# Rows of the experts gathered and normalized inside the second attention, its q and k inverse roots on GpSimd, its output bias added to the residual

### Which function is being tuned?

```python
x = _layernorm(x + _L0_ffn_ref(x, ...), axis=-1)
x = _layernorm(x + _L1_attn_ref(x, ...), axis=-1)

def _L0_ffn_ref(...):
    ...
    shared = jax.nn.silu(x @ w_gate.T) * (x @ w_up.T) @ w_down.T
    out = shared + expert_out.sum(axis=0)      # one expert for each row

def _L1_attn_ref(x, qkv_w, proj_w, proj_b, q_norm_w, k_norm_w):   # 16 heads of 8
    qkv = (x @ qkv_w.T).reshape(B, N, 3, H, Dh)
    q, k, v = (qkv[:, :, 0], qkv[:, :, 1], qkv[:, :, 2])
    q = _rmsnorm(q, q_norm_w)                  # w * (h * rsqrt(mean(h * h) + EPS))
    k = _rmsnorm(k, k_norm_w)
    attn = jnp.einsum('bnhd,bmhd->bhnm', q * scale, k)
    attn = jax.nn.softmax(attn, axis=-1)
    out = jnp.einsum('bhnm,bmhd->bnhd', attn, v).reshape(B, N, C)
    return out @ proj_w.T + proj_b
```

### What does the change do?

`collect` goes. Its work is done for each sequence in the second attention, three steps ahead of its columns: GpSimd copies the two tiles' indices, starts the two indirect DMAs (four steps ahead), adds the rows to x_all; VectorE takes mean and variance; GpSimd makes the inverse root with a power; VectorE normalizes into x; GpSimd writes x plus the output bias to x_all as the residual. The bias, now held in all 128 partitions, is no longer added by two matmuls with a row of ones. Of the inverse roots of q and k VectorE keeps the first guess, and the three Newton steps, four operations each, are on GpSimd. The four steps ahead of sequence 0 have the same form.

```diff
-def collect(nc, m, a):
...
         x = sb("x", [P, WIN, D])
+        y_rows, total, at = sb("y_rows", [P, 2, WIN, D]), sb("total", [P, WIN, D]), sb("at", [P, 2, WIN], I32)
+        stats_in, mv_in, rs_in = sb("stats_in", [P, WIN, 6]), sb("mv_in", [P, WIN, 2]), sb("rs_in", [P, WIN])
+        three_halves = sb("three_halves", [P, 2 * HEADS * WIN])
...
-        MAX_STEPS, NORM_STEPS = 4, 14
+        rows_in = [sem("rows_in0"), sem("rows_in1")]
+        at_ok, total_ok, stats_in_ok, var_in_ok, chain_in, rs_in_ok, x_kept, gate_in = (
+            sem(w) for w in ("at_ok", "total_ok", "stats_in_ok", "var_in_ok", "chain_in", "rs_in_ok", "x_kept", "gate_in"))
+        ss_ok, qk_rs_ok, chain_r = sem("ss_ok"), sem("qk_rs_ok"), sem("chain_r")
+        MAX_STEPS, NORM_STEPS = 4, 4
         TURN_AT = 15
+        STATS_AT, NORM_AT = 1, 9
...
-                        pe.matmul(b_y[:, w, :], oT[:, w * P:(w + 1) * P], m.proj[:], start=True, stop=False)
-                        k = pe.matmul(b_y[:, w, :], m.ones_row[:], m.proj_b[:], start=False, stop=True)
+                        k = pe.matmul(b_y[:, w, :], oT[:, w * P:(w + 1) * P], m.proj[:], start=True, stop=True)
...
+                def gather(b, p):
+                    n = times(g, b, WIN)
+                    wait(g, at_ok, b)
+                    g.sem_inc(gate_in, 1)
+                    g.tensor_copy(at[:, p, :], m.slot[:, bass.ds(n, WIN)]).then_inc(at_ok, 1)
+                    g.wait_ge(at_ok, b + 1)
+                    g.sem_inc(gate_in, 1)
+                    for w in range(WIN):
+                        g.indirect_dma_start(y_rows[:, p, w, :], None, a["sorted_y"],
+                                             bass.IndirectOffsetOnAxis(ap=at[:, p, w:w + 1], axis=0)).then_inc(rows_in[p], 16)
+                def add_rows(b, p):
+                    g.wait_ge(rows_in[p], times(g, b, 16) - 16 * p + 32)
+                    wait(g, x_ok, b)
+                    g.tensor_tensor(total[:], m.x_all[:, bass.ds(times(g, b, WIN), WIN), :], y_rows[:, p], ALU.add).then_inc(total_ok, 1)
+                def deviation_in(b):
+                    g.wait_ge(var_in_ok, b + 1)
+                    g.tensor_tensor(rs_in[:], mv_in[:, :, 1], m.ln_eps[:, 0:WIN], ALU.add).then_inc(chain_in, 1)
+                    g.wait_ge(chain_in, b + 1)
+                    g.tensor_tensor(rs_in[:], rs_in[:], m.half2[:, 0:WIN], ALU.pow).then_inc(rs_in_ok, 1)
+                def keep_x(b):
+                    g.wait_ge(x_ok, b + 1)
+                    g.sem_inc(gate_in, 1)
+                    g.tensor_tensor(m.x_all[:, bass.ds(times(g, b, WIN), WIN), :], x[:], across(m.proj_b[:], WIN), ALU.add).then_inc(x_kept, 1)
+                def qk_deviation(b):
+                    norm = Chain(g, chain_r, times(g, b, 3 * 4 - 1))
+                    g.wait_ge(ss_ok, b + 1)
+                    wait(g, n_ok, b)
+                    for k in range(3):
+                        norm(g.tensor_tensor(t[:], rs[:], rs[:], ALU.mult))
+                        norm(g.tensor_tensor(t[:], t[:], ss[:], ALU.mult))
+                        norm(g.tensor_tensor(t[:], t[:], three_halves[:], ALU.add))
+                        last = g.tensor_tensor(rs[:], rs[:], t[:], ALU.mult)
+                        if k < 2:
+                            norm(last)
+                    last.then_inc(qk_rs_ok, 1)
                 def step(b, p, with_columns, with_rows, with_parts, with_x, with_out):
+                    if with_x:
+                        add_rows(b + 3, 1 - p)
+                        if not isinstance(b, int) or b + 4 < SEQS:
+                            gather(b + 4, p)
+                    if with_parts:
+                        qk_deviation(b + 2)
+                    if with_x:
+                        deviation_in(b + 3)
+                        keep_x(b + 3)
...
+                gather(0, 0)
...
+                def statistics_in(b):
+                    v.wait_ge(total_ok, b + 1)
+                    for w in range(WIN):
+                        k = v.bn_stats(stats_in[:, w, :], total[:, w, :])
+                    k.then_inc(stats_in_ok, 1)
+                def moments_in(b):
+                    v.wait_ge(stats_in_ok, b + 1)
+                    wait(v, rs_in_ok, b)
+                    v.sem_inc(gate, 1)
+                    for w in range(WIN):
+                        k = v.bn_aggr(mv_in[:, w, :], stats_in[:, w, :])
+                    k.then_inc(var_in_ok, 1)
+                def layernorm_in(b):
+                    v.wait_ge(rs_in_ok, b + 1)
                     wait(v, xT_ps, b)
-                    v.tensor_scalar(x[:], m.x_all[:, bass.ds(b * WIN, WIN), :], 1.0, None, ALU.mult).then_inc(x_ok, 1)
+                    wait(v, x_kept, b)
+                    for w in range(WIN):
+                        k = v.tensor_scalar(x[:, w, :], total[:, w, :], mv_in[:, w, 0:1], rs_in[:, w:w + 1], ALU.subtract, ALU.mult)
+                    k.then_inc(x_ok, 1)
...
                     v.wait_ge(y_ps, b + 1)
+                    v.wait_ge(x_kept, b + 1)
...
-                        if with_x and h == 1:
-                            fetch(b + 3)
+                        if with_x and h == STATS_AT:
+                            statistics_in(b + 3)
+                        if with_x and h == STATS_AT + 1:
+                            moments_in(b + 3)
+                        if with_x and h == NORM_AT:
+                            layernorm_in(b + 3)
...
-                        if with_parts and h == 3:
-                            rsqrt_guess(v, norm, rs[:], ss[:], t[:])
-                        if with_parts and h in (4, 5, 7):
-                            rsqrt_newton(v, norm, rs[:], ss[:], t[:])
+                            norm(v.tensor_scalar(t[:].bitcast(I32), ss[:].bitcast(I32), 1, None, ALU.logical_shift_right))
+                            v.tensor_scalar(ss[:], ss[:], -0.5, None, ALU.mult)
+                            v.tensor_scalar(rs[:].bitcast(I32), t[:].bitcast(I32), -1.0, float(0x5F3759DF), ALU.mult, ALU.add).then_inc(ss_ok, 1)
                         if with_parts and h == 8:
+                            v.wait_ge(qk_rs_ok, b + 3)
...
-            collect(nc, m, a)
         if upto >= 3:
-            qk_norm_attention(nc, m)
+            qk_norm_attention(nc, m, a)
```

More of the change, by code:

```diff
@@ L150, in _ @@
                 chain = Chain(v, v_chain)
-                v.memset(m.ones_f[:], 1.0)
                 v.memset(m.sel_rows[:], 0.0)
@@ L1171, in rsqrt_newton, with qk_norm_attention @@
     chain(v.scalar_tensor_tensor(out=y, in0=t, scalar=1.5, in1=y, op0=ALU.add, op1=ALU.mult))
-def qk_norm_attention(nc, m):
+def qk_norm_attention(nc, m, a):
     with ExitStack() as ctx:
@@ L1309, in turn_max @@
                     pe.wait_ge(parts_ok, times(pe, b, 2) + (half + 1))
-                    wait(pe, set_ok, 3)
+                    wait(pe, set_ok, 4)
                     if half == 0:
@@ L1537, in _ @@
                 v.memset(max_parts[:], 0.0).then_inc(set_ok, 1)
-                v.wait_ge(set_ok, 3)
-                def fetch(b):
+                v.memset(three_halves[:], 1.5).then_inc(set_ok, 1)
+                v.wait_ge(set_ok, 4)
+                def statistics_in(b):
[12 more added lines that the diff above has]
+                    v.wait_ge(rs_in_ok, b + 1)
                     wait(v, xT_ps, b)
-                    v.tensor_scalar(x[:], m.x_all[:, bass.ds(b * WIN, WIN), :], 1.0, None, ALU.mult).then_inc(x_ok, 1)
+                    wait(v, x_kept, b)
+                    for w in range(WIN):
+                        k = v.tensor_scalar(x[:, w, :], total[:, w, :], mv_in[:, w, 0:1], rs_in[:, w:w + 1], ALU.subtract, ALU.mult)
+                    k.then_inc(x_ok, 1)
                 def normalize(b):
@@ L1964, in build @@
         m.causal, m.ones_b, m.upper_b = sb("causal", [P, P], BF16), sb("ones_b", [P, P], BF16), sb("upper_b", [P, P], BF16)
-        m.ones_f = sb("ones_f", [1, P])
         m.iota_e, m.iota_p = sb("iota_e", [P, EXPERTS]), sb("iota_p", [P, 1])
@@ L1971, in build @@
         m.router, m.sh_gate_up, m.sh_down = sb("router", [P, EXPERTS]), sb("sh_gate_up", [P, 2 * F]), sb("sh_down", [P, 2, D])
-        m.qkv, m.proj, m.proj_b = sb("qkv", [P, 3 * D]), sb("proj", [P, D]), sb("proj_b", [1, D])
+        m.qkv, m.proj, m.proj_b = sb("qkv", [P, 3 * D]), sb("proj", [P, D]), sb("proj_b", [P, D])
         m.ff_gate_up, m.ff_down = sb("ff_gate_up", [P, 2 * FF]), sb("ff_down", [P, 3, D])
@@ L1984, in build @@
         m.slot = sb("slot", [P, TILES], I32)
-        m.ones_row = m.ones_f[0:1, :]
         m.late_in = ctx.enter_context(nc.semaphore("late_in"))
@@ L2027, in lay_out @@
         "sh_down_T": c(i["L0_ffn_w_down"].T),
-        "qkv_T": c(i["L1_attn_qkv_w"].T), "proj_T": c(i["L1_attn_proj_w"].T), "proj_b": c(i["L1_attn_proj_b"].reshape(1, D)),
+        "qkv_T": c(i["L1_attn_qkv_w"].T), "proj_T": c(i["L1_attn_proj_w"].T), "proj_b": rows(i["L1_attn_proj_b"]),
```

### Where does the old version spend its time?

How to read it: one execution, slowest core, us unless ns; L and a number is a source line. 1 busy time by engine, 2 the same in 40 slices (tenths; PEclk the granted TensorE clock), 3 DMA queues, 4 the chain that set the end, 5 groups by cost and what they waited for, 6 DMA issues and landing times. The chain is left out here.

```text
span 2672.4 us, 57613 instructions
## 1 busy us (share of the span) xinstructions
PE 2289.7 (86%) x16845; PEld 1567.3 (59%) x16845; DVE 2079.9 (78%) x5250; ACT 1590.3 (60%) x4296; POOL 909.5 (34%) x1283
## 2 busy tenths in 40 slices
PE   2999999999999999989796049999999999966665
PEld 1777777777777777767464025555555555534444
DVE  6788888888888888756453668888888888859997
ACT  2666666666666666644232337777777777744444
POOL 2444444444444444457113701111111111125665
PEclk9999999999999999989898559999999999988988
DMA  7200000000000000001221100000000000000000
GB/s 226 63 1 0 0 0 0 0 0 0 0 0 0 0 0 0 0 20 40 72 74 54 53 1 2 0 0 0 0 0 0 0 0 0 1 1 14 14 16 20
DMA packets 49405, 44.83 MB, mean 17 GB/s; under 512 B 6513, under 2 KB 40370, under 8 KB 49330
## 3 DMA queue, kind: packets, MB, share of 16 engines
q1 hardware_dynamic: 42114, 29.59, 3.8%
q0 software_dynamic: 6016, 13.64, 1.7%
q10 hardware_dynamic: 1200, 0.67, 0.1%
HBM read 23.96 MB, written 19.92 MB: 16 GB/s over the span
## 5 line engine op out<-in xcount | busy, mean ns | idle before, releaser
L485 POOL TENSOR_TENSOR a_probs<-a_probs,a_rden 128x256 f32<-128x256 f32 (+1 forms) x512 | 412.1, 826 | 642.0 <-DVE a_rden L525 642.0
L446 ACT ACTIVATE a_probs<-a_masked,a_nmax 128x128 f32<-128x128 f32 (+1 forms) x1024 | 450.5, 448 | 1.2 <-DVE a_nmax L519 1.2
L1618 DVE TENSOR_REDUCE q_nmax<-ps 128x2 f32<-128x512 f32 x512 | 348.2, 689 | 49.9 <-PE ps L1304 37.2
L514 DVE TENSOR_TENSOR a_masked<-ps,a_mask 128x768 f32<-128x768 f32 x256 | 245.1, 957 | 155.9 <-PE ps L364 137.6
L1459 ACT ACTIVATE gate_up<-ps 128x512 f32<-128x512 f32 x512 | 298.6, 609 | 98.3 <-PE ps L1329 93.2
L432 ACT ACTIVATE a_qkT<-ps 128x512 f32<-128x512 f32 x256 | 153.0, 598 | 324.4 <-PE ps L354 324.4
L519 DVE TENSOR_REDUCE a_nmax<-a_masked 128x2 f32<-128x256 f32 (+1 forms) x512 | 259.1, 548 | 8.9
L1496 POOL TENSOR_TENSOR q_qn<-q_qn,q_q_stack 128x256 f32<-128x256 f32 x64 | 43.0, 672 | 579.4 <-ACT q_q_stack L1433 579.4
L364 PE MATMUL ps<-a_qkT 64*128 64x128 f32 (+1 forms) x2048 | 237.2, 350 | 1.4 <-ACT a_qkT L432 1.4
L388 PE MATMUL ps<-a_pT,pool_a 128*64 128x256 f32 (+1 forms) x2048 | 223.0, 338 | 1.7 <-DVE a_pT L531 1.2
L1304 PE MATMUL ps<-pool_a 128*128 128x256 bf16 x1024 | 200.3, 278 | 22.7 <-DVE pool_a L1577 10.0
(11 more groups left out here) (279 smaller groups left out, 4764.9 us busy)
## 6 DMA issues: line engine op xcount, KB each, us to landing
sorted_x<-pool_a SPq DMA_DIRECT2D x5, 1024.0 KB, 9.6
e_x<-sorted_x SPq DMA_DIRECT2D x80, 64.0 KB, 1.8
sorted_y<-e_y POOLq DMA_DIRECT2D x40, 128.0 KB, 2.2
gate_up<-in_gate_up SPq DMA_DIRECT2D x1, 4096.0 KB, 14.0
out<-f_o SPq DMA_DIRECT2D x32, 128.0 KB, 1.8
sorted_x<-b_rows,slot POOLq DMA_INDIRECT x64
sorted_x<-pool_a SPq DMA_DIRECT2D x16, 64.0 KB, 1.5
pool_a<-sorted_y,slot POOLq DMA_INDIRECT x64, 2.5
```

The costliest lines, as they stand in the source:

```text
L446: e = act.activation(probs[:, c % 2, g, part], masked[:, c % 2, g, part], ACT.Exp, bias=nmax[:, c % 2, w, g:g + 1], accum_out=den[:, c % 2 ...
L485: g.tensor_tensor(part, part, spread(rden[:, c % 2, w, :], (w + 1) * P), ALU.mult).then_inc(p_ok, 1)
L514: v.tensor_tensor(masked[:, c % 2], b_s[:, :, 0:COLS], across(row, 2), ALU.add).then_inc(masked_ok, 1)
L1618: v.tensor_reduce(nmax[:, :, h], b_rows[h % 2].rearrange("p (w t) -> p w t", w=WIN), AX.X, ALU.max, negate=True).then_inc(max_ok, 1)
```

### What were the times without the change?

| what | us |
|---|---|
| time, median of 3 runs (2668.81 to 2672.75) | 2669.43 |
| profiled execution: time | 2674.1 |
| profiled execution: span | 2672.4 |
| busy in the span: PE, DVE, ACT, POOL | 2289.7, 2079.9, 1590.3, 909.5 |
| `collect`, from its first gather (1455.90) to the first memset of the second attention (1548.45) | 92.6 |
| first tile of x of the second attention | at 1554.49 |
| one step of the second attention's loop: line 1594 goes from 1658.4 to 2267.3 in 25 steps, so 608.9 / 25 | 24.36 |

### What was expected?

GpSimd's serial gathers set the stretch before the second attention; TensorE and VectorE share the loop's limit. 2669 - 90 (start) - 18 (loop) + 7 (steps before it) = 2568 us, expected between 2540 and 2598; faster with 0.96.

### Faster or slower?

New time over old: 0.9627, so faster.

The changed kernel takes 2572.45 us (median of 4 runs, 2570.19 to 2573.21) where the kernel before takes 2670.55 us (4 runs, 2668.81 to 2672.75): 98.1 us less, a ratio of 0.9627 with a 95% interval of 0.9615 to 0.9639. The two profiled executions have spans of 2569.9 and 2672.4 us, so they differ by 102.5 us.

| stretch | before, us | after, us | difference |
|---|---|---|---|
| start to the experts' last store (code all but untouched) | 1449.1 | 1445.7 | -3.4 |
| last store to the first x of the second attention | 105.4 | 16.2 | -89.2 |
| first x to the first output add | 80.0 | 82.9 | +2.9 |
| first to last output add, 31 steps | 732.9 | 714.3 | -18.6 |
| last output add to the end | 305.0 | 310.8 | +5.8 |

The account below looks back on a forecast made before the run.

Parts of the forecast that it names:

- The start of the attention: From the experts' last store to the second attention's first x: first x at 1464 in place of 1554.5, 90 us less.
- TensorE and VectorE share the limit of the loop: Second attention's loop: PE busy 180 and VectorE 173 of 196 us, so both share the limit and wait for each other.
- 0.6 us a step, 18 us in all: Gain in the second attention's loop, from a step of 24.4 us, with some of the relief lost in stalls.
- the 2.6 us: Per loop step, VectorE loses nine Newton operations and the copy of x, with gaps; 1.4 us comes back.
- GpSimd's chain of 4 to 5 us has to end before slot 8. It fits.: Each loop step: GpSimd takes about 10 us more, including twelve small operations in a chain, and has room for it.
- the way by which the kernel was said to become slower: GpSimd's list becomes each step's longest chain, holding x, q, k over 3.2 us in 32 steps: 2680 us; slower 0.03.
- Stalls of small VectorE operations beside GpSimd: In the loop, a small VectorE operation beside GpSimd averages 337 ns against 166, so some gain goes in stalls.
- 7 us for the steps ahead of the loop: Charge of 7 us for longer chains in the three steps before the second attention's loop.

### Why was the prediction right, and where it was off?

The kernel took 2572 us where 2568 us were forecast. The main cause of the measured outcome is the removed stage: it kept TensorE idle for 105.4 us between the experts' last store and the attention's first x, and 16.2 us are left. With the fused gather and normalization as the only change the kernel took 2597.9 us, 76 us less than the kernel before beside it (2674.0 us); with the separate stage put back into the changed kernel it took 2634.1 us, 61.6 us more than without it.

- **The start of the attention, forecast at 90 us.** Right: 89.2 us. The first tile of x was expected some 8 us behind the first gather; it came 9.0 us behind it (1452.9 to 1461.9).
- **TensorE and VectorE share the limit of the loop.** Right, and shown: putting the bias matmuls back on TensorE cost 19.3 us, putting the Newton steps back on VectorE cost 23.1 us, and both together 25.4 us. Each was worth less than its own length, because the other engine or GpSimd then ended last.
- **0.6 us a step, 18 us in all.** Right in size: 0.52 us a step, 18.6 us between the first and the last output add. But two parts under it were off, and so the size is in part luck. VectorE's busy time fell by 0.53 us a step and not by 1.2 us: what it lost was 2.24 us of busy time (the 2.6 us had counted gaps), what it got 1.50 us, and 0.21 us were stalls. And the step that failed was "it fits", the next point; with a shorter chain the loop gained 1.14 us a step, nearly twice the forecast.
- **"GpSimd's chain of 4 to 5 us has to end before slot 8. It fits."** The chain's length was right, 4.6 us, but it did not fit. It can only start when VectorE has the first guess, behind the fourth of a step's 16 row maxima (1704.38 us in one step), and VectorE reaches the normalizing in slot 8 at 1708.77, while the chain ends at 1709.15: VectorE waits 0.53 us a step on average. With two Newton steps in place of three, the last refinement left out, the kernel took 2548.8 us, 23.7 us less, and a step 23.22 us instead of 23.84 us. GpSimd's added work as such was 8.1 us a step where 10 us were forecast; its room was enough, its chain too long. So the way by which the kernel was said to become slower, GpSimd's list as the longest chain of a step, was at work, at 0.6 us and not at the 3.2 us that it would have needed.
- **Stalls of small VectorE operations beside GpSimd.** They came, on another instruction: VectorE's casts of 16 elements rose from 196 to 333 ns on average, and the subtraction that was at 337 ns fell to 167 ns. Four casts and two subtractions a step make 0.2 us more.
- **7 us for the steps ahead of the loop.** Too much by 4 us: 2.9 us measured. This and the next point nearly cancel, which is luck.
- **Not in the sum.** The feed-forward starts 4.4 us later behind the attention than before, 5.6 us after GpSimd's last operation in place of 1.2 us. Its cause is open. The five kernels with gathers in the attention's loop have this gap and the three without do not; two gathers at the attention's start, in a kernel with the separate stage, left it at 1.2 us in one run.

### What carries over to other kernels?

A stage that leaves the busiest engine idle is worth most of its length when its work can be done piece by piece, a few steps ahead, in the pipeline behind it: here 89 us were gained for 27 us elsewhere, most of them as 0.7 us in each step of the loop. As the only change it was worth 76 us. When work goes to a slower engine because that has room, don't count its busy time but follow its chain: from the operation that releases it to the slot where its result is due. And when two engines share a limit, what an operation costs depends on its slot, and two reliefs do not add (19.3 and 23.1 us alone, 25.4 us together); judge them by what ends last in the slot, not by an engine's busy share.

### What did the runs show of the hardware?

GpSimd was busy 11.2 of 23.84 us a step and still on the critical path: an operation on 128x64 floats took 0.29 to 0.32 us there and started every 0.39 us in a chain, where VectorE, in the kernel before, took 0.17 to 0.23 us for the operations of a Newton step and started one every 0.26 us.

A VectorE cast or subtraction with operands in SBUF can last as long as the GpSimd operation beside it: the cast that started at 1712.09 ended at 1712.80, GpSimd's add ran from 1712.03 to 1712.77. In the kernel before it was the subtraction, which ended at 1709.10 with GpSimd's operation (1709.07):

```profile
1708.60 0.50 DVE L1571 TENSOR_TENSOR q_rest<-q_rest,q_max_parts 128x16 f32<-128x16 f32 x1
```

```profile
1708.40 0.67 POOL L1496 TENSOR_TENSOR q_qn<-q_qn,q_q_stack 128x256 f32<-128x256 f32 x1 [15.44 <-ACT q_q_stack L1433]
```

VectorE's maximum over PSUM in the changed kernel, at 1712.72 beside GpSimd's operation of 1712.73, took its usual 0.68 us. The Trainium skill's page "SBUF — State Buffer", section "Who interferes with whom", says that the two engines share a pair of SBUF ports, that whoever has it keeps it for the whole instruction, and that on trn2 a `tensor_reduce` never contends for it. These rows agree with the last two; that the ports are the cause of the stalls no run here shows by itself.

TensorE's pause before the attention fell from 107 to 18 us, and TensorE started no warmer. From the first x to about the first output add (80.0 and 78.1 us) the mean granted clock was 0.76 of full speed before and 0.75 after, and in the stretch just ahead of the first x it stood at 0.50, the lower of the two levels (1.2 GHz), in both. The windows of the kernel before and of the changed one:

```profile
1455.90:1554.50 98.60, 0.00 (x0) 0.00 (x0) 54.09 (x232) 25.52 (x64) 60.72 (x64) 0.50 0.16 43
1554.50:1634.50 80.00, 55.86 (x411) 34.15 (x411) 60.25 (x162) 42.30 (x74) 5.08 (x9) 0.76 0.00 1
```

```profile
1451.84:1461.90 10.06, 0.00 (x0) 0.00 (x0) 6.13 (x13) 0.00 (x0) 5.93 (x9) 0.50 0.10 26
1461.90:1540.00 78.10, 50.66 (x369) 31.04 (x370) 54.05 (x138) 40.07 (x69) 35.20 (x77) 0.75 0.03 8
```
